# Small paced transfers, narrow score tiles, and unread products in an eight-core four-layer network

### What is the reference?

```python
h = _L0_tok_ref(x, ...)                       # 64 rows x 16 places x 128, from 5000 genes
h = h + _L0_attn_ref(_layernorm(h), ...)      # selective scan
h = h + _L0_ffn_ref(_layernorm(h), ...)       # switch experts
h = h + _L1_attn_ref(_layernorm(h), ...)      # delta rule over 64 rows
h = h + _L1_ffn_ref(_layernorm(h), ...)       # 8 LSTM experts, top 2, 64 steps of 16 places
h = h + _L2_attn_ref(_layernorm(h), ...)
h = h + _L2_ffn_ref(_layernorm(h), L2_ffn_W)
h = h + _L3_attn_ref(_layernorm(h), ...)
h = h + _L3_ffn_ref(_layernorm(h), ...)       # 8 groups x 16 heads on 100 latents

def _expert(x_seq, Wi, Wh, b, Wo, bo):        # in _L1_ffn_ref, one per expert and pick
    def step(carry, xt):
        h, c = carry
        gates = xt @ Wi + h @ Wh + b
        i_, f_, g_, o_ = jnp.split(gates, 4, axis=-1)
        c = sigmoid(f_) * c + sigmoid(i_) * tanh(g_)
        h = sigmoid(o_) * tanh(c)
        return (h, c), h @ Wo + bo
# _L2_attn_ref: causal linear attention within a row of 16 places, 8 heads of 16
kv = jnp.cumsum(jnp.einsum('bshd,bsht->bshdt', k, v), axis=1)
out = jnp.einsum('bshd,bshdt->bsht', q, kv);  ctx = jnp.exp(-jnp.exp(n))[..., None] * out
# _L2_ffn_ref: one of 8 matrices per token, by the bin of its first feature
for k in range(N_BINS):
    out = out + (memf == k)[:, None] * (xf @ W[k])
# _L3_attn_ref: causal softmax attention within a row, 8 heads of 64
weights = softmax(where(mask, -inf, Q K^T) / 8);  values = weights @ V
```

### Which lines change?

The mask spread of the recurrent layer goes out in 14 pieces (64 places, four steps, each), one in every fourth step; the small layers' weights go in pieces of 256 columns (128 KB), one in a step between them; the coefficients go in four pieces in steps 48 to 51. Two of the eight input weight matrices are prepared before the masks instead of after. The group weights are issued one by one: projections and output weights of group 0 in `linear_attention`, projections of group 1 in `binned_experts`, output weights 1 in `causal_attention`, projections 2 in `compress`, output weights 2 and 3 in `heads`. In the two attention layers scores are computed for spans of 32 tokens, in tiles 32 wide, with four times as many products, each in its 32 partitions; the softmax has one exponential, and VectorE transposes it in blocks of 32. The gate projections of `linear_attention` follow the scores. `binned_experts` spreads each token's expert flag over the partitions with a product, multiplies the transposed input by it, and lets TensorE add over the experts. `idle_products` are products of 256 columns whose result nobody reads: 6 at the end of `lstm_experts`, 1 and 1 in `linear_attention`, 3 in `binned_experts`, 5 in `causal_attention`, 4 in `compress`.

```diff
+IDLE = 256
+SPAN = 32
+SPANS = P // SPAN
...
+def idle_products(c, bank, moving, n):
+    for _ in range(n):
+        c.nc.tensor.matmul(bank[:, 0:IDLE], c.ident[:, :], moving[:, 0:IDLE], start=True, stop=True)
...
-            for group in range(W1_BUFS):
-                if group < G_BUFS:
-                    load_group(sp, c, A, group)
-                load_group_w1(sp, c, A, group)
+            load_group(sp, c, A, 0)
+            load_group_w1(sp, c, A, 0)
...
-            act.wait_ge(s["qkps"], 2)
+            for u in range(LGROUPS):
+                a(QK[:, u, :], projected(u), ACT.Identity, bias=w("qkn_b")[:, u:u + 1]).then_inc(s["q"], 1)
+            act.wait_ge(s["nps"], 1)
             for u in range(2 * LGROUPS, LINEAR_UNITS):
-                a(gate[:, u - 2 * LGROUPS, :], projected(u), ACT.Exp, bias=w("qkn_b")[:, u:u + 1]).then_inc(s["qk"], 1)
-            act.wait_ge(s["qk"], LINEAR_UNITS)
+                a(gate[:, u - 2 * LGROUPS, :], projected(u), ACT.Exp, bias=w("qkn_b")[:, u:u + 1]).then_inc(s["n"], 1)
+            act.wait_ge(s["n"], LGROUPS)
             a(gate[:, :, :], gate[:, :, :], ACT.Exp, scale=-1.0).then_inc(s["gate"], 1)
...
+            idle_products(c, psV, w("qkn"), 1)
...
-                    ins = mm(psS[:, j, g * P:(g + 1) * P], QK[rows, LGROUPS + g, :], QK[rows, g, :],
-                             start=True, stop=True)
+                    for q in range(SPANS):
+                        ins = mm(psS[span(q), j, g * SPAN:(g + 1) * SPAN], QK[rows, LGROUPS + g, span(q)],
+                                 QK[rows, g, span(q)], start=True, stop=True)
             ins.then_inc(s["sps"], 1)
...
-                    ins = mm(psV[j * HEAD_SLOT:(j + 1) * HEAD_SLOT, g * P:(g + 1) * P],
-                             V[:, h * HEAD_SLOT:(h + 1) * HEAD_SLOT], S[:, j, g, :], start=True, stop=True)
+                    for q in range(SPANS):
+                        ins = mm(psS[j * HEAD_SLOT:(j + 1) * HEAD_SLOT, q, (LGROUPS + g) * SPAN:(LGROUPS + g + 1) * SPAN],
+                                 V[span(q), h * HEAD_SLOT:(h + 1) * HEAD_SLOT], S[span(q), j, g, :],
+                                 start=True, stop=True)
             ins.then_inc(s["ops"], 1)
+            idle_products(c, psQ[:, 0, :], w("qkn"), 1)
...
+        @block.sync
+        def _(sp):
+            load_group(sp, c, A, 1)
...
-            o.after(v.tensor_tensor(K[:, :], above[:, 0:n_exp], above[:, 1:n_exp + 1], ALU.subtract))
+            v.tensor_tensor(K[:, :], above[:, 0:n_exp], above[:, 1:n_exp + 1], ALU.subtract).then_inc(s["k"], 1)
+            dve.wait_ge(s["xT"], 1)
             for half in range(2):
                 experts = slice(half * n_exp // 2, (half + 1) * n_exp // 2)
-                dve.wait_ge(s["out"], half + 1)
-                ins = v.tensor_tensor(picked[:, experts, :], psE[:, experts, :],
-                                      K[:, experts].unsqueeze(2).broadcast_to([P, n_exp // 2, P]), ALU.mult)
-            o.after(ins)
-            o.after(v.tensor_reduce(total[:, :], picked[:, :, :].rearrange("p e d -> p d e"), AX, ALU.add))
-            v.tensor_tensor(c.T[:, 0, :], c.T[:, 0, :], total[:, :], ALU.add)
+                dve.wait_ge(s["spread"], half + 1)
+                v.tensor_tensor(picked[:, experts, :], psE[:, experts, :],
+                                XT[:, :].unsqueeze(1).broadcast_to([P, n_exp // 2, P]), ALU.mult
+                                ).then_inc(s["picked"], 1)
+            dve.wait_ge(s["out"], 1)
+            v.tensor_tensor(c.T[:, 0, :], c.T[:, 0, :], psO[:, 0:P], ALU.add)
...
+            idle_products(c, psO, W, 3)
             pe.wait_ge(s["x"], 1)
             nc.tensor.transpose(psT[:, 0:P], X[:, 0, :], c.ident[:, :]).then_inc(s["xps"], 1)
-            pe.wait_ge(s["xT"], 1)
-            for half in range(2):
-                experts = slice(half * n_exp // 2, (half + 1) * n_exp // 2)
-                nc.tensor.matmul(psE[:, experts, :].rearrange("p e d -> p (e d)"), XT[:, :],
-                                 W[:, half * HALF:(half + 1) * HALF], start=True, stop=True).then_inc(s["out"], 1)
+            pe.wait_ge(s["k"], 1)
+            for e in range(n_exp):
+                ins = mm(psE[:, e, :], K[:, e:e + 1].broadcast_to([P, P]), c.ident[:, :], start=True, stop=True)
+                if e % (n_exp // 2) == n_exp // 2 - 1:
+                    ins.then_inc(s["spread"], 1)
+            for e in range(n_exp):
+                if e % (n_exp // 2) == 0:
+                    pe.wait_ge(s["picked"], e // (n_exp // 2) + 1)
+                ins = mm(psO[:, 0:P], picked[:, e, :], W[:, e * P:(e + 1) * P], start=e == 0, stop=e == n_exp - 1)
+            ins.then_inc(s["out"], 1)
...
+            load_group_w1(sp, c, A, 1)
...
-            act.wait_ge(s["top"], 1)
-            for h in range(CHEADS):
-                ins = a(pr[:, h, :], L[:, h, :], ACT.Exp, bias=top[:, h:h + 1], accum_out=total[:, h:h + 1])
-                if h % 4 == 3:
-                    ins.then_inc(s["exp"], 1)
-            act.wait_ge(s["tps"], 1)
-            a(prT[:, 0:4, :].rearrange("p h t -> p (h t)"), psT[:, 0, :], ACT.Copy).then_inc(s["pT"], 1)
             act.wait_ge(s["vps"], 1)
-            a(vals[:, :, :], psO[:, :, :], ACT.Copy).then_inc(s["vals"], 1)
+            a(V[:, :], psV, ACT.Copy).then_inc(s["v"], 1)
+            act.wait_ge(s["sub"], 1)
+            a(pr[:, :, :], L[:, :, :], ACT.Exp, scale=float(CDIM) ** -0.5).then_inc(s["exp"], 1)
...
-            o.after(v.scalar_tensor_tensor(L[:, :, :], psS[:, :, :].rearrange("p a (b t) -> p (a b) t", t=P),
-                                           float(CDIM) ** -0.5, w("mask").unsqueeze(1).broadcast_to([P, CHEADS, P]),
-                                           ALU.mult, ALU.add))
-            v.tensor_reduce(top[:, :], L[:, :, :], AX, ALU.max, negate=True).then_inc(s["top"], 1)
+            o.after(v.tensor_tensor(L[:, :, :].rearrange("p (r a) t -> p r a t", r=2),
+                                    psS[:, :, 0:CPAIRS * SPAN].rearrange("p r (a t) -> p r a t", t=SPAN),
+                                    w("mask").unsqueeze(1).unsqueeze(1).broadcast_to([P, 2, CPAIRS, SPAN]), ALU.add))
+            o.after(v.tensor_reduce(top[:, :], L[:, :, :], AX, ALU.max))
+            v.tensor_tensor(L[:, :, :], L[:, :, :], wide(top[:, :]), ALU.subtract).then_inc(s["sub"], 1)
+            dve.wait_ge(s["exp"], 1)
+            o.after(v.tensor_reduce(total[:, :], pr[:, :, :], AX, ALU.add))
+            o.after(v.reciprocal(inv[:, :], total[:, :]))
+            v.tensor_tensor(pr[:, :, :], pr[:, :, :], wide(inv[:, :]), ALU.mult).then_inc(s["pr"], 1)
+            dve.wait_ge(s["pr"], 1)
+            v.transpose(prT[:, :, :].rearrange("p h t -> p (h t)"), pr[:, :, :].rearrange("p h t -> p (h t)")
+                        ).then_inc(s["pT"], 1)
...
+            idle_products(c, psP[:, 0, :], w("q"), 5)
...
-                    ins = mm(psS[:, r, pair * P:(pair + 1) * P], QK[rows, 0, pair, :], QK[rows, 1, pair, :],
-                             start=True, stop=True)
+                    for q in range(SPANS):
+                        ins = mm(psS[span(q), r, pair * SPAN:(pair + 1) * SPAN], QK[rows, 0, pair, span(q)],
+                                 QK[rows, 1, pair, span(q)], start=True, stop=True)
             ins.then_inc(s["sps"], 1)
...
-                    ins = mm(psO[r * CDIM:(r + 1) * CDIM, pair, :], V[:, (2 * pair + r) * CDIM:(2 * pair + r + 1) * CDIM],
-                             prT[:, r * CPAIRS + pair, :], start=True, stop=True)
-            ins.then_inc(s["vps"], 1)
+                    for q in range(SPANS):
+                        ins = mm(psO[r * CDIM:(r + 1) * CDIM, q, pair * SPAN:(pair + 1) * SPAN],
+                                 V[span(q), (2 * pair + r) * CDIM:(2 * pair + r + 1) * CDIM],
+                                 prT[span(q), r * CPAIRS + pair, :], start=True, stop=True)
+            ins.then_inc(s["ops"], 1)
...
-        FAR = ((NEAR, HALF), (HALF, TOKENS))
-        FAR_ISSUE, TAIL_ISSUE = 12, 20
+        FAR_STEPS = 4
+        FAR = FAR_STEPS * PLACES
+        FAR_PIECES = (TOKENS - NEAR) // FAR
+        TAIL_STEP, TAIL_PIECE, COEF_STEP, COEF_TRACKS = 4, 256, STEPS - 16, 4
...
-            for part, (lo, hi) in enumerate(FAR):
-
-                if part == 0:
+            def far_masks(n):
+                cols = slice(NEAR + n * FAR, NEAR + (n + 1) * FAR)
+                if cols.stop <= HALF:
                     sp.wait_ge(s["kept_near"], 16)
                 else:
                     sp.wait_ge(s["kept"], 16)
-                    sp.wait_ge(h_row[0], FAR_ISSUE)
-                sp.dma_start(maskB[:, :, lo:hi],
-                             mask_rows[:, lo:hi].unsqueeze(0).broadcast_to([P, TRACKS, hi - lo])
-                             ).then_inc(s["rest"], 16)
+                sp.dma_start(maskB[:, :, cols], mask_rows[:, cols].unsqueeze(0).broadcast_to([P, TRACKS, FAR])
```

(108 more changed lines are left out.)

68 lines of the change are left out of this document (40 added, 28 removed).

### What does the profiler show before the change?

One profiled execution on the slowest core, in us unless ns is written; L12 is line 12 of the kernel. 1 busy time (PEld: TensorE's weight loads), 2 busy tenths in 40 slices (PEclk: granted clock), 3 DMA queues, 4 the chain that ended last, 5 costly groups with the idle time before them and its releaser, 6 DMA issues. The chain is left out here.

```text
span 1070.3 us, 27851 instructions; the slowest of 8 cores (1049.8 to 1070.3 us)
## 1 busy us (share of the span) xinstructions
PE 817.7 (76%) x12111; PEld 588.8 (55%) x12111; DVE 714.7 (67%) x1582; ACT 425.5 (40%) x1062; POOL 115.6 (11%) x98
## 2 busy tenths in 40 slices
PE   4566547788794765938569889998997677999876
PEld 1111112323442455937449789988986456687654
DVE  4567665999584589977538868987885332445634
ACT  0000006862164653612135445554552134576544
POOL 0000010000002000000140000000000004674620
PEclk9899988799796888558769989999998568899978
DMA  9999920000102895000070211011000921235200
GB/s 274 322 342 343 341 93 0 0 0 1 48 1 73 213 229 162 1 2 4 0 245 5 66 60 39 25 46 58 5 5 8 337 113 47 91 130 205 80 1 2
DMA packets 17259, 107.39 MB, mean 100 GB/s; under 512 B 1985, under 2 KB 6513, under 8 KB 7281
## 3 DMA queue, kind: packets, MB, share of 16 engines
q1 hardware_dynamic: 17138, 105.62, 30.6%
HBM read 88.73 MB, written 0.11 MB: 83 GB/s over the span
## 5 line engine op out<-in xcount | busy, mean ns | idle before, releaser
L1601 PE MATMUL lstm_psG<-lstm_wi_less,lstm_xm 128*32 128x128 f32 x4096 | 147.6, 274 | 11.6 <-issue 10.9
L1612 PE MATMUL lstm_psG<-lstm_w,lstm_hT 128*32 128x128 f32 x4032 | 146.8, 277 | 6.1 <-issue 4.3
L1601 PEld LDWEIGHTS lstm_psG<-lstm_wi_less,lstm_xm 128*32 128x32 f32 x4096 | 122.9, 110 | 16.1 <-issue 14.3
L322 PE MATMUL emb_acc<-gene_ring 128*64 128x512 f32 x312 | 82.3, 655 | 63.3 <-DVE gene_ring L299 63.3
L299 DVE TENSOR_TENSOR gene_ring<-gene_ring 128x2048 f32<-128x2048 f32 x39 | 89.4, 2292 | 54.4 <-DMA gene_ring<-in_genes 54.3
L1612 PEld LDWEIGHTS lstm_psG<-lstm_w,lstm_hT 128*32 128x32 f32 x4032 | 114.3, 110 | 17.1 <-issue 7.2
L322 PEld LDWEIGHTS emb_acc<-gene_ring 128*64 128x64 f32 x312 | 20.5, 146 | 124.3 <-DVE gene_ring L299 98.2
L561 DVE TENSOR_TENSOR_SCAN mamba_state<-mamba_dA,mamba_du 128x1088 f32<-128x1088 f32 x32 | 74.3, 2399 | 0.1
L1420 ACT ACTIVATE lstm_cellt<-lstm_cell 128x128 f32<-128x128 f32 x128 | 39.7, 310 | 77.1 <-DVE lstm_cell L1522 77.1
L615 PE MATMUL mamba_psO<-mamba_state,mamba_wa 128*128 128x512 f32 x128 | 62.1, 612 | 9.6 <-DVE mamba_state L561 9.6
L1416 ACT ACTIVATE lstm_sig<-lstm_psG 128x256 f32<-128x256 f32 x128 | 49.2, 384 | 46.3 <-PE lstm_psG L1612 45.2
(11 more groups left out here) (466 smaller groups left out, 1526.1 us busy)
## 6 DMA issues: line engine op xcount, KB each, us to landing
gene_ring<-in_genes SPq DMA_DIRECT2D x39, 1120.0 KB, 16.7
group_w_ring<-in_g_w SPq DMA_DIRECT2D x8, 2048.0 KB, 11.5
delta_y_rolled<-delta_y SPq DMA_DIRECT2D x16, 896.0 KB, 5.5
group_ring<-in_g_qkv SPq DMA_DIRECT2D x8, 1224.5 KB, 8.8
lstm_w<-in_lstm SPq DMA_DIRECT2D x1, 2560.0 KB
lstm_w<-in_lstm SPq DMA_DIRECT2D x1, 2048.0 KB, 9.0
lstm_maskB<-lstm_mask_rows SPq DMA_DIRECT2D x1, 2048.0 KB, 12.9
lstm_maskB<-lstm_mask_rows SPq DMA_DIRECT2D x1, 1536.0 KB, 10.5
```

The lines of the kernel that those rows point to most:

```text
L322: ins = nc.tensor.matmul(acc[half * ROWS:(half + 1) * ROWS, q * HALF:(q + 1) * HALF], rows[:, EMB + P:EMB_ROW], rows[:, lo:lo + HALF], sta ...
L1601: ins = mm(gate_rows(t % 2, g, j, chunk), rows, columns_of(WI, e, chunk), start=j == 0, stop=alone and j == MEMBERS - 1)
L1612: ins = mm(gate_rows(t % 2, g, j, chunk), rows, columns_of(w("wh"), e, chunk), start=False, stop=j == MEMBERS - 1)
```

### How fast was the old version?

| what | value |
|---|---|
| time, median of 3 runs | 1076.01 us (1072.5 to 1076.09) |
| the profiled execution: its time, its span | 1072.05 us, 1070.3 us |
| spans of the 8 cores in it | 1049.8 to 1070.3 us |
| busy: PE, DVE, ACT, POOL | 817.7, 714.7, 425.5, 115.6 us |
| small layers on 128 tokens, first to last instruction | 826.7 to 873.8 us |
| of them linear, binned, causal | to 839.2, to 850.5, to 873.8 us |
| `compress`, first instruction; `heads`, first | 874.0 us; 887.7 us |

### Faster or slower?

Run time went up by 5.4%.

The changed kernel took 1144.08 us (median of 4, 1129.91 to 1162.39) against 1076.05 us. It is slower: 1.0545 times the time before, with a 95% interval of 1.0464 to 1.0626. The prediction was 1060 us.

What follows compares the result with a forecast made beforehand. It took TensorE's stream of small products to set the recurrent layer's span, with instructions late behind large transfers. Gains of 9 + 2.5 + 4 = 15.5 us off 1076 gave 1060 us, range 1046 to 1073.

Steps and rivals of the forecast that it cites:

- the first term: Recurrent layer: mask and weight pieces of 128 to 256 KB leave short stalls; 9 us recovered, paced masks the main part.
- The reading of the traces before: Recurrent layer: 88, 205 and 102 missing matmul records, 10.9 us, read as instruction supply held up behind large transfers.
- the idea that small transfers spare TensorE: Recurrent layer: pieces of 128 to 256 KB should leave only short TensorE stalls, recovering 9 us.
- The rival that came true: Recurrent layer: fourteen 128-byte-run mask pieces stall TensorE each time; with costly split and unread products, about 1083 us; slower 0.06.
- any slower ending: Whole kernel: the chance of ending slower than the kernel before, beyond the within-0.5% band, given as 0.06.
- Its other half: Small layers, same rival: split and unread products cost more than narrow tiles save; about 1083 us in all, slower 0.06.
- The end of the recurrent layer: Last 32 products, 6.76 us on a reduced clock: products nobody reads should hold the clock, 2.5 us gained.
- The small layers: Linear, binned and causal layers: narrower score work less split and unread product costs, clock included, 4 us net gain.
- the masked scale: Causal layer: at a quarter of its width, the 1.22 us operation becomes some 0.4 us.
- the split products: Causal layer: 16 records in 1.98 us become 64, counted against the 3 to 4 us saved by narrow scores.
- Group weights one by one: Group weights issued singly are ready in time; given no gain, 0 us.

### Why was the prediction wrong?

**The main cause.** The change cut the masks of the recurrent layer into 14 transfers of 256 KB whose runs are 128 bytes long, so each is 2048 packets. Behind each of them (the first two together) TensorE stopped, for nothing that another engine released: 87.9 us of such waits on the slowest core against 15.2 before, and 69.8 us more in the recurrent layer in the mean of the cores. TensorE's own instructions came late: they arrive by DMA in packets of 16 KB, one every 3 to 5 us in an undisturbed stretch, and ahead of 13 of the 14 gaps of over 1 us such a packet came 6.2 to 30.0 us after the one before it, with at least 1688 mask packets in between. With only the layout altered, so that a piece of the same 256 KB is 128 packets of 2 KB, the waits were 6.8 us and the kernel took 1042.44 us, 0.970 of the kernel before (0.966 to 0.975), where the change itself gave 1.0545 (1.0464 to 1.0626). The paced masks put alone into the kernel before cost the whole loss (1160.25 us in one run); masks in two transfers with the rest of the change gave 0.979 (0.975 to 0.983).

**The step that failed** is the first term: pieces of 128 to 256 KB "should leave short stalls", with 9 us recovered and the paced masks as the main part. In place of the 9 us of gain the layer lost 69.8 us. The prediction took a transfer's size in bytes as the measure of its stall, and a DMA share of 71% as the mark of one; after the change the longest gap, of 15.5 us, came at a share of 15%, and the one of 8.2 us at 25%. Transfers of 2048 packets landed in 10.5 us with 128 bytes in a packet (256 KB), in 9.8 us with 256 (512 KB), and in 10.5 and 12.9 us with 768 and 1024 (the two of the kernel before). Against the layer with 128 packets in each piece, fourteen of them cost 6.4 us each, seven cost 6.7, and two cost 4.1. Packets aren't all of it, as a weight transfer of 1.4 MB in only 128 packets of 11 KB, which landed in 6.2 us, had a gap of 2.7 us behind it in the kernel before. But cutting the two old transfers into 14 was cutting the bytes while multiplying the packets by seven. The Trainium skill, "DMA: Bandwidth & Descriptors", section "Why small descriptors are slow (HBM only)", states a fixed overhead for each packet, 27% at 256 bytes; the trace agrees in kind but shows more, as 256 KB took 10.5 us in 128-byte packets and 3.2 us in 2 KB packets.

**The reading of the traces before** was right, and the remedy drawn from it wrong. The prediction took TensorE's missing records in the recurrent layer for instructions that came late, held up behind transfers. The records of the instruction packets show it: in the gap of 8.2 us that follows a mask piece issued at 598.23 us, the packet ahead had started at 597.46, the next started at 610.10, behind 1946 of the piece's 2048 packets, and TensorE went on at 612.44. In all 13 gaps behind masks it went on 2.2 to 2.6 us after the start of the late packet; with 128 packets of 2 KB in a piece the instruction packets kept coming every 3 to 5 us. The gaps also lie before the same products of the program in four kernels (25 recurrent products ahead of the next input group: 15.47, 12.46, 5.55 and 3.16 us), as they would at the edges of instruction blocks. Where in the DMA system the instruction packet waits is not shown. The Trainium skill, "Runtime: NRT & Kernel Launch", section "Instruction fetch mechanics", has the sequencer fetch instructions in blocks of 256 through a DMA queue, mostly hidden. The trace agrees on the blocks (254 product and weight-load records for each instruction packet); hidden they were not, at 87.9 us of waits. And the idea that small transfers spare TensorE was right where packets are few: with mask pieces of 128 packets of 2 KB and the weights in pieces of 128 KB, TensorE's idle time in the steps fell by 9.9 us in the mean of the cores (19.5 to 9.6), about the 9 us of the prediction. The recurrent layer as a whole took 278.0 us against 297.4; of these 19.4 us, 4.6 lie ahead of the steps, where two of the input weight matrices are prepared earlier. The prediction put that at nothing, and no run shows it by itself.

**The rival that came true** was in the prediction: pieces with runs of only 128 bytes stall TensorE each time. That half is what happened, but its price was far too small: the rival gave 1083 us, and any slower ending a chance of 6%. Its other half, that the split and unread products cost more than the narrow tiles save, did not come true, as the small layers gained 11.1 us. In the kernel before, the second mask transfer, also 2048 packets, already had a gap of 4.8 us behind it. Fourteen times that is 67 us, an estimate, and the steps lost 76.4. It is a rough one, as the first mask transfer had no gap of over 1 us behind it. The row was in the same trace and wasn't multiplied.

**The end of the recurrent layer**, 2.5 us for unread products that hold the clock: on the slowest cores the last 32 products went from 6.76 to 3.84 us, at a granted clock (the share of TensorE's full clock that the chip allows) of 1.00 instead of 0.54, and in the mean of the 8 cores from 5.80 to 3.84, 2.0 us. Without the unread products they took 6.1 us in the mean. Right in mechanism and near in size.

**The small layers**, 4 us: mis-sized. They gave 11.1 us (44.9 to 33.8), of it 8.3 in the causal layer (22.7 to 14.4), 1.7 in the binned and 1.1 in the linear one. The prediction had the masked scale right (0.42 us, after 1.22) but charged the split products as a cost; 64 records of 32x32 took 1.05 us at a granted clock of 0.61 where 16 of 128x128 had taken 1.98 at 0.50. It also gave the clock too little: the causal layer's 16 query and key records went from 3.78 to 2.05 us, as its granted clock rose from 0.65 to 0.86. With mask pieces of few packets the three layers took 34.3 us with the unread products and 38.3 without them, so about 4 of the 11 us are theirs, 2.0 of it in the linear layer, and about 7 come from the rest. Without them the linear layer took 13.3 us, 2.2 more than before: there the rest of the change costs time by itself.

**Group weights one by one**, 0 us: `compress` became 1.6 us longer in the mean of the cores, of which leaving out the unread products gives back 0.6, and `heads` is unchanged. No run took the sequence of the group weights apart, so its share in the small layers' gain is open.

### What carries over to other kernels?

Before a transfer is cut into pieces, count its packets, from the run that is contiguous on both sides: a cut across rows keeps the packets of the whole in every piece. Lay the source and the tile out by piece first; here that alone turned 1.0545 of the time before into 0.970. The profile's rows of DMA queues for a window show whether instruction packets still come while a transfer is under way. Where a long unrolled stream of small products shows waits for "issue" behind transfers, multiply the gap behind one such transfer by the number that a change would send, as a first estimate.

### What did the runs show of the hardware?

- TensorE's instructions come as DMA packets of 16 KB, one for each 254 of its product and weight-load records, and they are late behind a transfer of many packets: 12.6 us apart instead of 3 to 5 at a piece of 2048, with TensorE back 2.3 us after the late one.
- Transfers of 2048 packets took 9.8 to 12.9 us to land (medians where there were several) whether a packet held 128, 256, 768 or 1024 bytes; 512 packets of 128 bytes took 4.2 us, and 128 packets of 2 KB 3.2 us.
- TensorE stood still for 15.5 us with the DMA engines 15% busy and for 8.2 us with 25% (10 to 48% in the 13 gaps behind masks), and in a window with 22% it executed 356 records, nearly the full rate of 361 in 10 us: the share of busy DMA time doesn't show the disturbance. In that second window the next mask piece, issued at 776.31 us, was already under way.
- A stall costs more than its length, as the granted clock stays low behind it. Windows of core 1 of the changed kernel, the gap and what followed (length, busy time and records of PE, PEld, DVE, ACT and POOL, granted clock, DMA share, GB/s):

```profile
604.20:612.40 8.20, 0.04 (x3) 0.00 (x0) 1.63 (x6) 0.42 (x2) 0.00 (x0) 0.75 0.25 57
612.40:620.00 7.60, 7.56 (x227) 7.50 (x230) 4.38 (x16) 2.96 (x12) 0.00 (x0) 0.82 0.12 6
620.00:627.00 7.00, 7.00 (x263) 6.61 (x256) 6.41 (x25) 3.99 (x17) 0.00 (x0) 1.00 0.13 26
```

  At the rate of the last row, 263 records in 7.0 us or 37.6 in a us, the second would have had 286 in its 7.6 us. It has 227 at a granted clock of 0.82, with the engine busy throughout: the 59 missing ones are some 1.6 us, an estimate.
- Splitting each of 16 products of the value product into four of 32x32 made them no dearer: the 64 records took 1.05 us, 16 ns apiece, at a granted clock of 0.61, the 16 before 1.98 us at 0.50.
